# Attention scores from high and low 16-bit parts of q and k instead of from single precision

### What is the reference?

```python
def attention(query, key, value, tau, delta, Wq, bq, Wk, bk, Wv, bv, Wo, bo):
    q = _split_heads(query @ Wq.T + bq)
    k = _split_heads(key @ Wk.T + bk)
    v = _split_heads(value @ Wv.T + bv)
    scores = jnp.einsum('bhqd,bhkd->bhqk', q, k)
    scores = scores * tau[:, :, None, None] + delta[:, None, None, :]
    scores = scores / jnp.sqrt(jnp.asarray(DK, scores.dtype))
    p_attn = jax.nn.softmax(scores, axis=-1)
    x = jnp.einsum('bhqk,bhkd->bhqd', p_attn, v)
    x = x.transpose(0, 2, 1, 3).reshape(query.shape[0], -1, H * DK)
    return x @ Wo.T + bo

x = x + attention(_layernorm(x), ctx, ctx, tau[:, None], delta, ...)
x = x + experts(_layernorm(x), ...)
```

### What was edited?

q is written to SBUF in two 16-bit parts, scaled by 16 (the factor that the weights bring along): ScalarE writes the high part from PSUM, and VectorE reads the same PSUM bank again and writes what is left as the low part; only then is the block of q ready. In the prologue VectorE multiplies the keys by tau over all partitions, rounds them to 16 bits, subtracts, and copies both parts into the block matrix. TensorE makes three partial products (high-high, high-low, low-high) of each quad of heads, 12 matmuls per tile and the same two for delta. The factor 16 goes into delta and is taken out in the scale of the exponentials.

```diff
--- before.py
+++ after.py
@@ -102,6 +102,7 @@
         gate = keep(2 * KB * E // 2, F16).rearrange("p (h k e) -> p h k e", h=2, k=KB)
         tau_k = keep(B)
         bq_c = keep(KB)
+        bq_s = keep(KB)
         bk_c = keep(KB)
         upb = keep(PLACES * KB)
         stat1 = keep(2 * 6).rearrange("p (i c) -> p i c", i=2)
@@ -125,13 +126,14 @@
 
         wq = att(KB * D, F16).rearrange("p (h k n) -> p h k n", h=2, k=KB)
         wo = att(KB * D, F16).rearrange("p (h k n) -> p h k n", h=2, k=KB)
-        kblk = att(B * QUADS * 4 * SK).rearrange("p (b g n) -> p b g n", b=B, g=QUADS)
+        kblk = att(B * QUADS * 4 * SK, F16).rearrange(
+            "p (h b g n) -> p h b g n", h=2, b=B, g=QUADS)
         vblk = att(B * PAIRS * VW, F16).rearrange("p (h b r n) -> p h b r n", h=2, b=B, r=PAIRS)
         delta3 = att(B * SK // 2, BF16)[0:3, :].rearrange("p (b n) -> p b n", b=B)
         bo_b = att(D)
         shb_b = att(D)
         xT = att(2 * KB * S // 2, F16).rearrange("p (h k t) -> p h k t", h=2, k=KB)
-        qT = att(2 * KB * 4 * P).rearrange("p (i k t) -> p i k t", i=2, k=KB)
+        qT = att(2 * KB * 4 * P, F16).rearrange("p (i h k t) -> p i h k t", i=2, h=2, k=KB)
         xin = att(2 * D).rearrange("p (i n) -> p i n", i=2)
         xn1 = att(2 * D).rearrange("p (i n) -> p i n", i=2)
         xhl = att(2 * D, F16).rearrange("p (i h n) -> p i h n", i=2, h=2)
@@ -165,6 +167,7 @@
         ctx_f = pro(KB * B * SK).rearrange("p (k b n) -> p k b n", k=KB, b=B)
         ctx_2 = pro(KB * B * 2 * SK).rearrange("p (k b d n) -> p k b d n", k=KB, b=B, d=2)
         k_f = pro(KB * B * SK).rearrange("p (k b n) -> p k b n", k=KB, b=B)
+        k_hl = pT.rearrange("p h r t -> p (h r t)").rearrange("p (h k b n) -> p h k b n", h=2, k=KB, b=B)
         v_f = pro(B * D).rearrange("p (b r n) -> p b r n", b=B, r=PAIRS)
         bv_b = pro(D)
         tau_b = pro(B)
@@ -258,7 +261,9 @@
         ln1_guess, ln1_steps, ln2_guess, ln2_steps, ln1_log, ln2_log = (
             sem("ln1_guess"), sem("ln1_steps"), sem("ln2_guess"), sem("ln2_steps"), sem("ln1_log"), sem("ln2_log"))
         xhi_done, xlo_done, xturn_done, xT_ready = sem("xhi_done"), sem("xlo_done"), sem("xturn_done"), sem("xT_ready")
-        q_mm, q_ready = sem("q_mm"), sem("q_ready")
+        q_mm, q_ready, q_hi_done, bq_scaled, k_scaled, k_hi_done, k_lo_done = (
+            sem("q_mm"), sem("q_ready"), sem("q_hi_done"), sem("bq_scaled"), sem("k_scaled"), sem("k_hi_done"),
+            sem("k_lo_done"))
 
         scores_done, max_done, sub_done, exp_done, plo_done = (
             sem("scores_done"), sem("max_done"), sem("sub_done"), sem("exp_done"), sem("plo_done"))
@@ -436,15 +441,15 @@
                     act.wait_ge(q_mm, count)
                     if s_count is not None:
                         act.wait_ge(scores_done, s_count)
-                    act.activation(qT[:, (q // KB) % 2, q % KB, :], src, ACT.Identity,
-                                   bias=bq_c[:, q % KB:q % KB + 1], scale=1.0 / WSCALE).then_inc(q_ready, 1)
+                    act.activation(qT[:, (q // KB) % 2, HI, q % KB, :], src, ACT.Identity,
+                                   bias=bq_s[:, q % KB:q % KB + 1]).then_inc(q_hi_done, 1)
 
                 def exps(i, count, pt_count=None):
                     act.wait_ge(sub_done, count)
                     if pt_count is not None:
                         act.wait_ge(pturn_done, pt_count)
-                    act.activation(phl[:, i, HI, :], prob[:, i, :], ACT.Exp)
-                    act.activation(prob[:, i, :], prob[:, i, :], ACT.Exp).then_inc(exp_done, 1)
+                    act.activation(phl[:, i, HI, :], prob[:, i, :], ACT.Exp, scale=1.0 / WSCALE)
+                    act.activation(prob[:, i, :], prob[:, i, :], ACT.Exp, scale=1.0 / WSCALE).then_inc(exp_done, 1)
 
                 def k_out(g):
 
@@ -467,6 +472,7 @@
                         x_hi(m + 2, lambda c, m=m: m + 2 + c)
                     if m < KB:
                         k_out(m)
+                act.wait_ge(bq_scaled, 1)
                 for q in range(KB + 1):
                     q_out(q, q + 1, src=first_q_ps[q % 2])
                 exps(0, 1)
@@ -663,9 +669,10 @@
                 step(dve.memset(vblk[SK:P, HI, :, :, 2 * DK + 1], WSCALE))
                 dve.wait_ge(tau_loaded, 64)
                 dve.tensor_scalar(tau_k, tau_b, float(DK) ** -0.5, None, ALU.mult).then_inc(tau_ready, 1)
+                dve.tensor_scalar(bq_s, bq_c, WSCALE, None, ALU.mult).then_inc(bq_scaled, 1)
 
                 dve.wait_ge(id_ready, 1)
-                step(dve.tensor_scalar(delta_f[0:3], delta_f[0:3], float(DK) ** -0.5, None, ALU.mult))
+                step(dve.tensor_scalar(delta_f[0:3], delta_f[0:3], WSCALE * float(DK) ** -0.5, None, ALU.mult))
                 for i in range(3):
                     step(dve.tensor_copy(delta_p[0:3], delta_f[0:3]))
                     step(dve.tensor_tensor(delta_f[0:3], delta_f[0:3], delta_p[0:3], ALU.subtract))
@@ -691,10 +698,17 @@
                 dve.wait_ge(tau_ready, 1)
                 for g in range(QUADS):
                     dve.wait_ge(k_read, g + 1)
+                    dve.tensor_tensor(k_f[:, g], k_f[:, g], tau_k.unsqueeze(2).to_broadcast([P, B, SK]),
+                                      ALU.mult).then_inc(k_scaled, 1)
+                    dve.wait_ge(k_scaled, g + 1)
+                    dve.tensor_copy(k_hl[:, HI, g], k_f[:, g]).then_inc(k_hi_done, 1)
+                    dve.wait_ge(k_hi_done, g + 1)
+                    dve.tensor_tensor(k_hl[:, LO, g], k_f[:, g], k_hl[:, HI, g], ALU.subtract).then_inc(k_lo_done, 1)
+                    dve.wait_ge(k_lo_done, g + 1)
                     for j in range(4):
                         r = slice(j * DK, (j + 1) * DK)
-                        ins = dve.tensor_tensor(kblk[r, :, g, j * SK:(j + 1) * SK], k_f[r, g],
-                                                tau_k[r, :].unsqueeze(2).to_broadcast([DK, B, SK]), ALU.mult)
+                        for h in range(2):
+                            ins = dve.tensor_copy(kblk[r, h, :, g, j * SK:(j + 1) * SK], k_hl[r, h, g])
                     ins.then_inc(kblk_ready, 1)
 
 
@@ -718,6 +732,17 @@
                     ins = dve.scalar_tensor_tensor(out=lo, in0=v_f[:, b], scalar=WSCALE, in1=hi,
                                                    op0=ALU.mult, op1=ALU.subtract)
                     ins.then_inc(vblk_ready, 1)
+                def q_lo(q, count, s_count=None, src=proj_ps):
+                    dve.wait_ge(q_hi_done, count)
+                    if s_count is not None:
+                        dve.wait_ge(scores_done, s_count)
+                    dve.scalar_tensor_tensor(out=qT[:, (q // KB) % 2, LO, q % KB, :], in0=src,
+                                             scalar=bq_s[:, q % KB:q % KB + 1],
+                                             in1=qT[:, (q // KB) % 2, HI, q % KB, :], op0=ALU.add, op1=ALU.subtract
+                                             ).then_inc(q_ready, 1)
+
+                for q in range(KB + 1):
+                    q_lo(q, q + 1, src=first_q_ps[q % 2])
                 dve.wait_ge(xlo_done, TB)
                 max_sub(0, 1)
 
@@ -760,6 +785,9 @@
                             if not (first and t == 1):
                                 dve.wait_ge(nlo_done, tiled(b, t - 1))
                             dve.tensor_scalar(xn2, x1, mv2[:, 0:1], rstd2, ALU.subtract, ALU.mult).then_inc(ln2_done, 1)
+                        q = t + KB + 1
+                        if there(first, last, q):
+                            q_lo(q, tiled(b, q + 1), tiled(b, 4 * (q // KB) - 4))
                         if not last:
                             m = TB + t + 1
                             stats1(m, tiled(b, t + 1), b * 64 + 16 * ((m - TB) // 2 + 1))
@@ -783,9 +811,10 @@
                         bank = scores_ps[:, a * 512:(a + 1) * 512]
                         for j in range(2):
                             g = 2 * a + j
-                            pe.matmul(bank[:, j * 256:(j + 1) * 256], qT[:, qi, g, col:col + P],
-                                      kblk[:, bass.ds(b, 1), g, :].rearrange("p o n -> p (o n)"),
-                                      start=(j == 0), stop=False, skip_group_check=True)
+                            for n, (h, i) in enumerate(PRODUCTS):
+                                pe.matmul(bank[:, j * 256:(j + 1) * 256], qT[:, qi, h, g, col:col + P],
+                                          kblk[:, i, bass.ds(b, 1), g, :].rearrange("p o n -> p (o n)"),
+                                          start=(j == 0 and n == 0), stop=False, skip_group_check=True)
                         last = pe.matmul(bank, ones3, delta3[:, bass.ds(b, 1), :].to_broadcast([3, PAIRS, SK]),
                                          start=False, stop=True, skip_group_check=True)
                     last.then_inc(scores_done, 1)
```

### Where does the old version spend its time?

One profiled execution on the slowest core, in us unless ns is written; L12 is line 12 of the kernel. 1 busy time (PEld: TensorE's weight loads), 2 busy tenths in 40 slices (PEclk: granted clock), 3 DMA queues, 4 the chain that ended last, 5 costly groups with the idle time before them and its releaser, 6 DMA issues. The chain is left out here.

```text
span 1239.8 us, 31297 instructions
## 1 busy us (share of the span) xinstructions
PE 1072.9 (87%) x10590; PEld 729.2 (59%) x10591; DVE 647.1 (52%) x1081; ACT 609.7 (49%) x1111; POOL 466.5 (38%) x397
## 2 busy tenths in 40 slices
PE   3888888888888886599999719999989999899995
PEld 3445455555545454467777517766767667676773
DVE  6659999998999676275444302322322322232232
ACT  3366677666766566355455303444334434344342
POOL 3145555554555444225556721222222222222222
PEclk9989999998999899699999959999999999999998
DMA  8002223222222222459999933545434434444443
GB/s 314 1 21 91 103 95 102 87 102 86 94 103 78 78 94 86 184 182 342 335 362 355 329 133 52 88 82 85 83 64 82 83 67 83 87 71 80 77 83 43
DMA packets 71361, 153.96 MB, mean 124 GB/s; under 512 B 9331, under 2 KB 9846, under 8 KB 71094
## 3 DMA queue, kind: packets, MB, share of 16 engines
q1 hardware_dynamic: 51072, 104.44, 25.5%
q0 software_dynamic: 18464, 46.50, 18.2%
q10 hardware_dynamic: 1686, 1.09, 0.3%
HBM read 88.47 MB, written 63.52 MB: 123 GB/s over the span
## 5 line engine op out<-in xcount | busy, mean ns | idle before, releaser
L980 PE MATMUL psum<-arena 128*128 128x128 f16 x4944 | 359.7, 224 | 16.0 <-issue 14.4
L980 PEld LDWEIGHTS psum<-arena 128*128 (+1 forms) x4944 | 320.4, 98 | 74.1 <-issue 22.0
L992 PE MATMUL psum<-arena 128*128 (+1 forms) x1236 | 283.6, 379 | 2.3 <-DVE arena L1480 1.3
L1005 DVE CAST arena<-arena 128x512 f16<-128x512 f32 x103 | 44.7, 434 | 429.9 <-ACT arena L1000 429.7
L1456 POOL DMA_INDIRECT out<-arena x71 | 110.3, 1554 | 399.1 <-DVE arena L1480 356.3
L311 PE MATMUL psum<-small,arena 128*128 128x128 f16 x2104 | 161.6, 227 | 109.7 <-DVE arena L756 35.3
L1419 ACT ACTIVATE arena<-psum 128x1024 f16<-128x1024 f16 x71 | 72.6, 1024 | 294.7 <-PE psum L311 294.7
L311 PEld LDWEIGHTS psum<-small,arena 128*128 128x128 f16 x2104 | 130.8, 102 | 134.8 <-DVE arena L756 46.2
L992 PEld LDWEIGHTS psum<-arena 128*128 128x128 f16 x1236 | 116.9, 98 | 124.7 <-issue 2.2
L319 PE MATMUL psum<-arena 128*128 128x512 f16 x768 | 180.0, 385 | 0.3
L1000 ACT ACTIVATE arena<-psum,small 128x128 f32<-128x128 f32 x412 | 117.6, 374 | 13.5 <-PE psum L980 12.4
(11 more groups left out here) (161 smaller groups left out, 1151.5 us busy)
## 6 DMA issues: line engine op xcount, KB each, us to landing
arena<-sorted_rows SPq DMA_DIRECT2D x71, 268.0 KB, 2.7
arena<-in_ffn_w SPq DMA_DIRECT2D x72, 256.0 KB, 3.0
xrows<-arena SPq DMA_DIRECT2D x32, 512.0 KB, 2.6
arena<-xrows SPq DMA_DIRECT2D x64, 256.0 KB, 6.2
arena<-in_x SPq DMA_DIRECT2D x57, 256.0 KB, 2.9
arena<-xrows POOLq DMA_DIRECT2D x32, 256.0 KB, 5.9
out<-arena SPq DMA_DIRECT2D x32, 256.0 KB
arena<-in_down_b SPq DMA_DIRECT2D x1, 2304.0 KB, 12.8
```

The lines of the kernel that those rows point to most:

```text
L980: last = pe.matmul(dst[:, m * P:(m + 1) * P], w, eT[:, j, c, k, :], start=(n == 0), stop=(n == 3 * KB - 1))
L992: last = pe.matmul(dst, hhl[:, j, a, k * P:(k + 1) * P], w, start=(n == 0), stop=(n == 3 * KB - 1))
```

### How fast was the old version?

| what | value |
|---|---|
| median of three runs | 1241.97 us |
| span of the profiled execution | 1239.8 us |
| busy over the span: PE, DVE, ACT, POOL | 1072.9, 647.1, 609.7, 466.5 us |
| 300 to 400 us (attention): PE, DVE, ACT, POOL busy | 86.48, 94.25, 69.84, 51.55 us; granted clock 1.00 |
| 400 to 500 us (mostly the last batch): the same | 78.89, 67.31, 61.98, 47.69 us; granted clock 0.91 |
| 560 to 620 us (shared expert): the same | 60.00, 28.91, 28.14, 32.47 us; granted clock 1.00 |
| L786 MATMUL, single precision, x256 | 73.3 us busy |

### What was expected?

A VectorE, ScalarE and GpSimd circle bounds the first three batches, with TensorE in it in the last; VectorE bounds the prologue. Terms +2 -5 -1 +3 +0.7 sum near 0; called 2 us under 1242: 1240 us, range 1229 to 1256.

### Did it help?

The kernel now needs 2.4% more time.

The changed kernel took 1267.61 us, the median of four runs (1266.75 to 1268.22), and the kernel before 1239.12 us (1234.55 to 1242.26). The ratio on record is 1.0244, with a 95% interval of 1.0208 to 1.0279 (the two medians alone give 1.0230): slower by 28.5 us, outside the range given.

A forecast was written before the change was run, and what follows sets the result against it.

The forecast's parts named there:

- The products get shorter: Score products: twelve 16-bit ones take 1.4 us, about 0.85 less per tile; 4 to 5 us less in the last batch.
- The new pass hides behind GpSimd in every tile: First three batches: VectorE's added 0.68 us PSUM pass costs 0 to 0.2 us a tile, 0 to 5 in all, 2 likely.
- strongest rival: New pass unhidden or waiting for ScalarE's high part: 27 tiles cost 0.7 us each, 1258 us; slower by over 1%: 0.19.
- The key work costs 2 to 4 us: Prologue, VectorE bounds: sixteen key writes of 9.6 us become three full-width passes and eight copies per quad, 2 to 4 us more.
- Each first query block gets a second hop: Prologue: each first query gets a second hop, with 0.7 us exposed once.

### Why was the prediction wrong?

The prediction was 1240 us, no change, and the kernel took 1267.6. The main cause of the loss is that q now reaches the scores by a second hop through VectorE. With that low pass left out of the loop over the batches the kernel took 1255.5 us, 12.2 us less, and the kernel before with the pass added alone took 1254.1 us, 13.9 us more than without it. In the traces the pass makes 8.7 and 9.3 us between the third maxima of the scores and the last. VectorE's work in the prologue, its amount and its order, is the second cause: the first maxima came at 74.56 us instead of 64.18. With the key split taken out of the prologue the whole took 6.6 us less, and with the first maxima moved ahead of the fifth low part 4.2 us less.

- **The products get shorter: right, but by less than forecast.** Twelve 16-bit products of 256 columns were put at 1.4 us, half the time of twelve with 512 columns. They take 1.64 us a tile (0.81 and 0.83), where eight single-precision passes took 2.2: 0.6 us less and not 0.85. It was to pay 4 to 5 us in the last batch, where TensorE is in the circle. In the changed kernel it pays nothing there: two tiles took 11.59 and 11.96 us instead of 14.15 and 13.16, but the one ahead took 16.02 instead of 13.79, with a wait of 2.42 us behind the new pass, and the last seven tiles together, from maxima to maxima, 85.6 us against 85.3. With the low pass left out they took 82.5, so the products are worth 2.9 us there.
- **The new pass hides behind GpSimd in every tile, at 0 to 5 us in all: this step failed.** In ordinary tiles it does hide: the two-input instruction behind it shrank from 1.51 to 0.86 us and the tile stayed at 13.8 us. But the forecast took one ordinary tile for all of them. In the fourth tile of each four ScalarE's high part comes behind another copy. VectorE waited 1.34 us for it, in order, with the next layer norm's statistics behind it, and ScalarE's copy of the attention output came late in turn. TensorE idled 2.42 us instead of 0.69, the twelve matmuls after that took 4.44 us instead of 2.75, and the two tiles around this took 29.8 us instead of 27.6. Such a wait of 2.42 to 2.58 us came in five fourth tiles, the slower matmuls behind it in two of them. Also, once in four tiles TensorE's score products waited 0.85 to 0.97 us for the low part itself. The prediction did name the wait for ScalarE's high part as its strongest rival, at 0.7 us for each of 27 tiles. The trace has it as nothing in most tiles and as much more in a few. With the pass behind the statistics in the fourth tile, TensorE's wait there was 0.56 us and the kernel took 1261.8 us, 5.8 us less, about half of what the pass costs. The other half is not settled; the waits of the score products for the low part were all still there. That idle time of TensorE turns into slower matmuls fits the granted clock (from 200 to 300 us 0.88 here, 0.97 before, and 1.00 with the pass left out), but no run holds the clock apart from the waits.
- **The key work costs 2 to 4 us: too small.** VectorE spent 13.8 us on the keys instead of 9.6, and with the split left out the first maxima came 4.9 us earlier. Behind it TensorE waited 4.71 us for the values instead of 2.27. Its next eight value products took 5.17 us instead of 3.70, but that is another cost: with the split left out they took 5.32. Nothing in the forecast stands for it, and its cause is open.
- **Each first query block gets a second hop, 0.7 us exposed once: this term was mis-sized.** Ahead of the scores the hop costs what was forecast (TensorE waited 1.72 us instead of 0.93). Behind them it costs 4 us more: the low part of the fifth block stands ahead of tile 0's maxima in VectorE's program, so these waited for a projection of 2.76 us, a copy of 0.69 and the pass of 0.75, although their scores were done at 70.4 us. With the two swapped the kernel took 1263.4 us, 4.2 us less.
- **The loop's backward jump was not counted.** After it TensorE stood still a second time, for 4.00 us, with nothing in the trace that it waited for. All six profiled kernels with 16-bit score products have this second pause, 3.31 to 4.00 us, with the low pass in the loop and without it (3.58 us); the two with single-precision scores don't. The two tiles around the jump took 34.8 us instead of 30.2. With the low pass left out they took 33.1, so 2.9 us of the loss there come without it. The Trainium skill (Runtime: NRT & Kernel Launch, section Instruction fetch mechanics) says that a taken branch out of the pages held forces a fetch of the target page before execution goes on. The trace agrees with the pause at the branch itself, 2.95 us here and 3.34 us before. That the second pause is one more fetch is a guess: no run moved the loop's start alone, so it is argued and not shown.

The sum came out near 0 because each loss in it was small; the range reached to 1256. Of the 28.5 us, the costs of the low pass and of the prologue's orders are shown by runs. Open are the slower value products, the second pause, 2.8 us between the last maxima and the next stage, and 2.9 us in stages that the change doesn't touch. With all three orders of VectorE changed together (the low pass of the fourth tile, the first maxima, and the key split moved behind the values) the kernel took 1254.8 us, 12.9 us less than the changed kernel and still 16.6 more than the kernel before; the key split then held up the first low parts of q (TensorE waited 4.10 us for one).

### What carries over to other kernels?

A pass added to an engine with slack has to be checked in every variant of the loop's body, not in the commonest tile: look at what its input waits for, and at what stands behind it in program order. When a value is split into a high part on one engine and a low part on the next, the second instruction inherits the first one's lateness, so place it where that part is surely done. In a prologue, ask of each long stretch on an engine which other engine's first work stands behind it.

### What did the runs show of the hardware?

- Slower matmuls came behind some of TensorE's short waits and not behind others of the same length. In the changed kernel five waits of 2.42 to 2.58 us were followed by twelve 512-column matmuls in 4.44 us twice and in 2.75 us three times; in the kernel before with the pass alone five waits of 2.43 to 3.03 us by 4.26 to 4.44 us three times and by 2.75 us twice. Behind waits of 0.69 us in the kernel before they took 2.75 us each time. So the cost of one such wait can't be read from one tile.
- A VectorE instruction with two SBUF inputs (128x512) took 0.69 us with GpSimd quiet, and 0.86 or 1.51 us when it began during a GpSimd instruction, by how much of that was left.
- At the backward jump of a long loop TensorE stood still for 2.95 to 3.5 us, and in the kernels with 16-bit score products a few transposes later again for 3.3 to 4.0 us.
